# A routing spread over other steps, a preparation with three output buffers, and fewer, longer register loads

### What does this kernel compute?

```python
# attention on layernorm(x)
q = x @ Wq.T + bq; k = x @ Wk.T + bk; v = x @ Wv.T + bv      # 16 heads of 8
scores = einsum('bhqd,bhkd->bhqk', q, k) / sqrt(8)           # causal mask
out = einsum('bhqk,bhkd->bhqd', softmax(scores), v) @ Wo.T + bo
x = x + out
# experts on layernorm(x)
gates = sigmoid(xf @ Wg)
vals, idx = top_k(gates, 2); vals = vals / vals.sum(-1)
shared = silu(xf @ Ws1) * (xf @ Ws3) @ Ws2
h = silu(einsum('td,edf->tef', xf, We1)) * einsum('td,edf->tef', xf, We3)
routed = einsum('tef,efd,te->td', h, We2, w)                 # w: vals at idx
x = x + (shared + routed) / 3
```

### Which lines change?

- Register loads: `GROUP` 6 becomes 24.
- Preparation: the low part of the queries moves from GpSimd to VectorE, straight out of PSUM (`low_queries`), and the high part becomes one activation. The parts have three buffers in place of two (`OUT_RING`). SyncE issues half of a group's query loads, a store of four parts, and the other half; ACT issues the key loads of group 0. 26 units of group 0 in place of 23 are woven in, from half-batch 5 on; and before the first scores 12 units of group 1 in place of 18. Group 0 then has one unit in each of its 40 steps.
- Steps of attention: the steps without units are 10, 11, 21, 22, 38 and 39; the turn stands at step 21 (24 in group 0) by itself.
- Routing: project at steps 38 and 39 of r = 1, xT at 38 and 39 of r = 2, logits at step 10 of r = 3; choose, count and rank at steps from (3, 21) to (0, 38), where r = 0 is in the next batch; batch 2 has steps of its own. GpSimd divides, weighs, places and scatters in `route_late` and `route_masks`, behind the split of the maxima, and the scatters of a batch spread over three groups. Of batch 2's scatters six in place of ten are in group 15, with three of batch 1's, and ten in place of six in feed-forward.
- End: the loads of the second result of each token go to ACT's queue.

The diff, cut:

```diff
-LOADS, GROUP = 8, 6
+LOADS, GROUP = 8, 24
...
-LEAD_AT = {6: range(0, 3), 7: range(3, 11), 8: range(11, 23)}
-LEAD = 23
-TURN_AFTER = 2
-NO_UNIT = (10, 11, 24, 25, 38, 39)
...
+LEAD_AT = {5: range(0, 2), 6: range(2, 7), 7: range(7, 14), 8: range(14, 26)}
+LEAD, LEAD_EARLY = 26, 12
+NO_UNIT = (10, 11, 21, 22, 38, 39)
 UNITS_AFTER = [u + 1 - sum(x <= u for x in NO_UNIT) for u in range(NSTEP)]
 
 
-def units_at(t):
-
+def turn_at(n):
+    return 24 if n == 0 else 21
+
+
+def units_at(n, t):
+
+    if n == 0:
+        s = LEAD_EARLY + t
+        return [(1, s) if s < NUNIT else (2, s - NUNIT)]
...
-    if b < B - 2:
-        return {(1, 24): ("project", 2 * b), (1, 30): ("project", 2 * b + 1), (2, 32): ("xT", 2 * b), (2, 38): ("xT", 2 * b + 1),
-                (3, 6): ("logits", b), (3, 34): ("count", b), (3, 38): ("rank", b)}.get(at)
-    return {(1, 24): ("project", 2 * b), (1, 30): ("project", 2 * b + 1), (2, 26): ("xT", 2 * b), (2, 32): ("xT", 2 * b + 1),
-            (2, 38): ("logits", b), (3, 14): ("count", b), (3, 18): ("rank", b)}.get(at)
+    if b == B - 2:
+        uses = {(1, 38): ("project", 2 * b), (1, 39): ("project", 2 * b + 1), (2, 26): ("xT", 2 * b), (2, 32): ("xT", 2 * b + 1),
+                (2, 38): ("logits", b), (3, 14): ("count", b), (3, 18): ("rank", b), (0, 22): ("count", b - 1), (0, 38): ("rank", b - 1)}
+    else:
+        uses = {(1, 38): ("project", 2 * b), (1, 39): ("project", 2 * b + 1), (2, 38): ("xT", 2 * b), (2, 39): ("xT", 2 * b + 1),
+                (3, 10): ("logits", b), (0, 22): ("count", b - 1), (0, 38): ("rank", b - 1)}
+    key = uses.get(at)
+    return key if key and key[1] >= 0 else None
...
-                if dm == 2 and s == TURN_AFTER and n + 1 < NG:
-                    keys.append(("turn", n + 1))
+            if u == turn_at(n) and n + 1 < NG:
+                keys.append(("turn", n + 1))
...
-CHOOSE_AT = (10, 12, 14, 17)
+CHOOSE_AT = ((3, 21), (3, 38), (0, 10), (0, 11))
...
-def fetch_queries(eng, mx, keep, q_parts, n):
+OUT_RING = 3
+
+
+def fetch_queries(eng, mx, keep, q_parts, n, heads=range(GH)):
 
     slot, q_flat = n % 3, q_parts.rearrange("b h r c -> (b h) r c")
-    for h in range(GH):
+    for h in heads:
...
-            fetch_queries(sp, mx, keep, q_parts, 0)
+            fetch_queries(sp, mx, keep, q_parts, 0, (0, 1))
             store_parts(2)
-            fetch_keys(sp, mx, keep, k_parts, 0)
+            fetch_queries(sp, mx, keep, q_parts, 0, (2, 3))
             store_parts(3)
             store_parts(4)
             sp.wait_ge(slot_fill, 4)
-            fetch_queries(sp, mx, keep, q_parts, 1)
+            fetch_queries(sp, mx, keep, q_parts, 1, (0, 1))
             store_parts(5)
+            fetch_queries(sp, mx, keep, q_parts, 1, (2, 3))
+            store_parts(6)
             fetch_keys(sp, mx, keep, k_parts, 1)
-            store_parts(6)
             store_parts(7)
-            for s in range(2):
-                sp.wait_ge(stored[s], STORED * B)
+            for i in range(OUT_RING):
+                sp.wait_ge(stored[i], STORED * len(range(i, 2 * B, OUT_RING)))
...
-            def low_parts(c):
-                b, s = divmod(c, 2)
-                if b > 0:
-                    pool.wait_ge(stored[s], STORED * b)
-                for full, high, low, h_done, l_done in ((qf, qh, ql, qh_done, ql_done), (kf, kh, kl, kh_done, kl_done)):
-                    pool.wait_ge(h_done, c + 1)
-                    nc.gpsimd.tensor_tensor(low[s][:], full[s][:], high[s][:].bitcast(F32), ALU.subtract).then_inc(l_done, 1)
+            def low_keys(c):
+                i = c % OUT_RING
+                if c >= OUT_RING:
+                    pool.wait_ge(stored[i], STORED * (c // OUT_RING))
+                pool.wait_ge(kh_done, c + 1)
+                nc.gpsimd.tensor_tensor(kl[i][:], kf[i][:], kh[i][:].bitcast(F32), ALU.subtract).then_inc(kl_done, 1)
...
+            def low_queries(c):
+                i = c % OUT_RING
+                dve.wait_ge(qh_done, c + 1)
+                if c >= OUT_RING:
+                    dve.wait_ge(stored[i], STORED * (c // OUT_RING))
+                nc.vector.scalar_tensor_tensor(out=ql[i][:], in0=ps_q, scalar=bias_cols[:, 0:1], in1=qh[i][:].bitcast(F32), op0=ALU.add, op1=ALU.subtract).then_inc(ql_done, 1)
...
-            def q_and_k(c):
-                b, s = divmod(c, 2)
-                for full, high, mm, f_done, h_done, mm_done, l_done, col in (
-                        (qf, qh, ps_q, qf_done, qh_done, q_done, ql_done, 0), (kf, kh, ps_k, kf_done, kh_done, k_done, kl_done, 1)):
-                    act.wait_ge(mm_done, c + 1)
-                    if c > 1:
-                        act.wait_ge(l_done, c - 1)
-                    nc.scalar.activation(full[s][:], mm, ACT.Identity, bias=bias_cols[:, col:col + 1]).then_inc(f_done, 1)
-                    act.wait_ge(f_done, c + 1)
-                    if b > 0:
-                        act.wait_ge(stored[s], STORED * b)
-                    nc.scalar.activation(high[s][:], full[s][:], ACT.Copy).then_inc(h_done, 1)
+            def queries(c):
+                i = c % OUT_RING
+                act.wait_ge(q_done, c + 1)
+                if c >= OUT_RING:
+                    act.wait_ge(stored[i], STORED * (c // OUT_RING))
+                    act.wait_ge(ql_done, c - OUT_RING + 1)
+                nc.scalar.activation(qh[i][:], ps_q, ACT.Identity, bias=bias_cols[:, 0:1]).then_inc(qh_done, 1)
+
+            def keys(c):
+                i = c % OUT_RING
+                act.wait_ge(k_done, c + 1)
+                if c >= OUT_RING:
+                    act.wait_ge(stored[i], STORED * (c // OUT_RING))
+                    act.wait_ge(kl_done, c - OUT_RING + 1)
+                nc.scalar.activation(kf[i][:], ps_k, ACT.Identity, bias=bias_cols[:, 1:2]).then_inc(kf_done, 1)
+                act.wait_ge(kf_done, c + 1)
+                nc.scalar.activation(kh[i][:], kf[i][:], ACT.Copy).then_inc(kh_done, 1)
...
+                    queries(c - 1)
+                    keys(c - 1)
+                if c == 4:
+                    for i in range(2):
+                        act.wait_ge(stored[i], STORED)
+                    act.wait_ge(slot_fill, 2)
+                    fetch_keys(act, mx, keep, k_parts, 0)
...
             def route_early(n):
                 b, r = n // GB - 1, n % GB
+                if b >= 0 and r == 2:
+                    root(nc, pool, rt, keep["neg_half"], 2 * b)
+                    if b == B - 2:
+                        root(nc, pool, rt, keep["neg_half"], 2 * b + 1)
+                    else:
+                        normalise(2 * b)
+
+            def route_late(n):
+                b, r = n // GB - 1, n % GB
+                if b > 0 and r == 0:
+                    weigh(nc, pool, rt, b - 1)
                 if b >= 0 and r == 1:
                     divide(nc, pool, rt, 2 * b)
                     divide(nc, pool, rt, 2 * b + 1)
-                if b >= 0 and r == 2:
-                    root(nc, pool, rt, keep["neg_half"], 2 * b)
+                if b > 0 and r == 1:
+                    scatter(nc, pool, rt, b - 1, 0, 3)
+                if 0 <= b < B - 2 and r == 2:
                     root(nc, pool, rt, keep["neg_half"], 2 * b + 1)
-                    if b < B - 2:
-                        normalise(2 * b)
+                    normalise(2 * b + 1)
+                if b > 0 and r == 2:
+                    scatter(nc, pool, rt, b - 1, 11, 13)
                 if b == B - 2 and r == 3:
-                    scatter(nc, pool, rt, b, 0, 7)
-                if b > 0 and r == 0:
-                    pool_places(nc, pool, rt, b - 1)
-                    scatter(nc, pool, rt, b - 1, 0, 3)
-
-            def route_late(n):
-                b, r = n // GB - 1, n % GB
-                if 0 <= b < B - 2 and r == 2:
-                    normalise(2 * b + 1)
-                if 0 <= b < B - 2 and r == 3:
-                    weigh(nc, pool, rt, b)
-                if b > 0 and r == 0:
-                    scatter(nc, pool, rt, b - 1, 3, 5)
-                if b > 0 and r == 1:
-                    scatter(nc, pool, rt, b - 1, 13, 2 * TB)
+                    scatter(nc, pool, rt, b, 0, 2)
 
             def route_masks(n, c):
                 b, r = n // GB - 1, n % GB
-                if b > 0 and r == 0 and c >= 8:
-                    scatter(nc, pool, rt, b - 1, c - 3, c - 2)
-                if b > 0 and r == 1 and c < 4:
-                    scatter(nc, pool, rt, b - 1, 9 + c, 10 + c)
-                if b == B - 2 and r == 3 and 8 <= c < 11:
-                    scatter(nc, pool, rt, b, c - 1, c)
+                if b > 0 and r == 1 and c == 2:
+                    pool_places(nc, pool, rt, b - 1)
+                if b > 0 and r == 1 and c >= 8:
+                    scatter(nc, pool, rt, b - 1, c - 5, c - 4)
+                if b > 0 and r == 2 and c < 4:
+                    scatter(nc, pool, rt, b - 1, 7 + c, 8 + c)
```

(51 more changed lines are left out.)

47 lines of the change are left out of this document (23 added, 24 removed).

### What does the profiler show before the change?

How to read it: one execution, slowest core, us unless ns; L and a number is a source line. 1 busy time by engine, 2 the same in 40 slices (tenths; PEclk the granted TensorE clock), 3 DMA queues, 4 the chain that set the end, 5 groups by cost and what they waited for, 6 DMA issues and landing times. The chain is left out here.

```text
span 799.6 us, 14747 instructions
## 1 busy us (share of the span) xinstructions
PE 681.2 (85%) x4352; PEld 401.8 (50%) x4352; DVE 557.6 (70%) x1853; ACT 455.6 (57%) x1008; POOL 328.0 (41%) x452
## 2 busy tenths in 40 slices
PE   4778999999998999998999999997484788998960
PEld 3555544444443454444453444442384777777750
DVE  3547988998996878998878798732551765555535
ACT  5751278877874767875766675785221345555530
POOL 4971514222222622564622563326236015555550
PEclk9865589999997999999989898998757799999995
DMA  4474102111221211232211222012341112222219
GB/s 143 136 231 146 43 26 51 47 23 36 51 68 44 51 47 33 68 95 57 48 46 33 68 75 73 9 32 64 118 146 48 47 32 75 79 76 78 78 53 306
DMA packets 82942, 59.53 MB, mean 74 GB/s; under 512 B 40256, under 2 KB 69696, under 8 KB 82864
## 3 DMA queue, kind: packets, MB, share of 16 engines
q1 hardware_dynamic: 78416, 49.66, 23.1%
q0 software_dynamic: 4320, 8.92, 3.3%
q10 hardware_dynamic: 128, 0.02, 0.0%
HBM read 32.45 MB, written 23.48 MB: 70 GB/s over the span
## 5 line engine op out<-in xcount | busy, mean ns | idle before, releaser
L1025 ACT ACTIVATE probs<-ps_scores 128x512 f32<-128x512 f32 (+2 forms) x640 | 310.2, 561 | 147.0 <-PE ps_scores L1141 130.8
L232 PE MATMUL ps_max<-k_rows,q_diag 64*128 64x512 f32 (+7 forms) x768 | 238.3, 410 | 14.7 <-DVE row_max L250 5.9
L1141 PE MATMUL ps_scores<-q_diag,k_rows 64*128 64x512 f32 (+2 forms) x640 | 210.8, 436 | 4.9 <-ACT probs L1025 3.4
L253 DVE TENSOR_REDUCE row_max<-ps_max 128x1 f32<-128x512 f32 x256 | 166.9, 684 | 24.9 <-PE ps_max L232 21.2
L1194 PE MATMUL ps_out<-probs,v_one 128*32 128x512 f32 (+3 forms) x1536 | 170.6, 534 | 0.0
L1141 PEld LDWEIGHTS ps_scores<-q_diag,k_rows 64*128 64x128 f32 x640 | 102.9, 197 | 130.4 <-ACT probs L1025 100.1
L926 POOL TENSOR_SCALAR_AFFINE_SELECT probs<-probs 128x512 f32<-128x512 f32 x128 | 81.7, 638 | 209.0 <-ACT probs L1025 208.8
L232 PEld LDWEIGHTS ps_max<-k_rows,q_diag 64*128 64x128 f32 x768 | 122.9, 202 | 78.1 <-DVE row_max L250 45.6
L250 DVE CUSTOM_DVE_ANT_0 masked<-ps_max,mask_bf 128x64 bf16<-128x64 f32 (+7 forms) x256 | 114.6, 452 | 27.1 <-PE ps_max L232 25.3
L250 DVE CUSTOM_DVE_ANT_0 masked<-ps_max,mask_bf,row_max 128x512 bf16<-128x512 f32 (+7 forms) x256 | 131.3, 513 | 0.0
L1349 POOL DMA_INDIRECT y_tok<-y,rows x71 | 68.2, 960 | 91.3 <-DVE y L1425 75.1
(11 more groups left out here) (202 smaller groups left out, 857.6 us busy)
## 6 DMA issues: line engine op xcount, KB each, us to landing
rows<-x_sorted SPq DMA_DIRECT2D x71, 65.0 KB
q_diag<-q_parts SPq DMA_DIRECT2D x64, 72.0 KB
k_rows<-k_parts SPq DMA_DIRECT2D x64, 64.0 KB
spare<-y_tok SPq DMA_DIRECT2D x16, 256.0 KB, 5.8
heads_out<-heads SPq DMA_DIRECT2D x128, 18.0 KB
x_all<-in_L_attn_x SPq DMA_DIRECT2D x4, 512.0 KB
q_parts<-qh SPq DMA_DIRECT2D x8, 256.0 KB, 3.0
k_parts<-kh SPq DMA_DIRECT2D x8, 256.0 KB, 3.1
```

The lines of the kernel that those rows point to most:

```text
L232: ins = nc.tensor.matmul(mx.ps[:, bank, at:at + n], keep["q_diag"][slot][rows, i, :, :].rearrange("p h r -> p (h r)"), keep["k_rows"][slot ...
L253: ins = nc.vector.reduce_max(best, src, AX)
L1025: nc.scalar.activation(probs[:, c % SLOTS_P, h:h + together, 0:w], ps_scores[:, i % 4, 0:together * w].rearrange("p (h w) -> p h w", h=tog ...
L1141: nc.tensor.matmul(out, k_rows[slot][rows, P * j:P * j + P], moving, start=True, stop=True).then_inc(scores_done, 1)
```

### How fast was the old version?

| | us |
|---|---|
| the three runs | 797.62, 802.77, 795.65 |
| their median | 797.62 |
| the profiled execution | 801.6 |
| its span | 799.6 |
| TensorE busy | 681.2 (85%) |
| VectorE busy | 557.6 (70%) |
| ACT busy | 455.6 (57%) |
| GpSimd busy | 328.0 (41%) |

### What happened to the run time?

| | before | after |
|---|---|---|
| median of four runs, us | 800.19 | 774.08 |
| lowest to highest | 795.65 to 806.24 | 773.28 to 775.05 |
| profiled execution, its span | 801.6, 799.6 | 773.28, 771.6 |

What follows compares the result with a forecast made beforehand. TensorE sets the pace, VectorE close behind. Terms -3.5 - 15.5 - 3.5 - 9.5 - 0.5 = -32.5 took the profiled 801.6 us to 769.1; with the runs' median 0.5% lower, 765 us, range 752 to 784.

Steps and rivals of the forecast that it cites:

- Slot loop: Feed-forward's slot loop: three register loads replace twelve, about -9.5 us, bounds -11 and -2.
- The price of the loads: Slot loop: 0.26 us per access, four numbers together being one access; 24 numbers cost 1.6 us, 23 cost 2.1.
- rival B: Slot loop: register loads cost per number, 4.7 us for 24, so 7.6 us less won: 773 us; chance 0.10.
- A: Attention with routing: the clock falls as before, so 8.9 us are not won: 774 us; chance 0.16.
- C: Preparation: queues are only re-dealt and the barrier comes 6.5 us later: 772 us; chance 0.06.
- Attention: Groups 6 to 14: 6.6 us less idle and 8.9 less from low clock, -15.5 us, between -3.6 and -27.
- D: Attention: all low-clock stretches go, with the waits before them, 11.5 us more won: 754 us; chance 0.07.
- E: Groups 6 to 14: clock falls at each step without units, 33.70 us a group, slower: 808 us; chance 0.05.
- Preparation: Before first scores: fewer units, -6.2 us, group 0 pays +2.5, barrier unchanged; about -3.5, bounds -7 and +3.
- Group 15 and feed-forward: Spreading group 15's scatters: -3.5 us, between 0 and -5.6; four more scatters at feed-forward's start cost nothing.
- The cover: Feed-forward's start: added scatters hide beside roots for which GpSimd waits on VectorE; without it they cost 5 us.
- End: Kernel's end: half of the result loads on ACT's queue, -0.5 us, between -1.5 and +1, DMA engines being 0.88 busy.

Runs made afterwards that it cites:

- the control: The changed kernel run again with no edit, in the second set of experiments: 777.35 us, ratio 0.963 to the kernel before; slot loop 122.6 us.
- the bunched kernel: The changed kernel with seven scatters of batch 2 back to back in group 15 again, and six in feed-forward: 787.39 us, ratio 0.975.

### Why was the prediction right, and where it was off?

**Slot loop: the step that failed.** The price of the loads was about right: 1.6, 1.6 and 2.1 us were predicted, 1.80, 1.63 and 2.34 measured, and rival B (4.7 us) falls. (Two slips in the working changed nothing. A, B and C in one come to 788, still under 789.6. And as worded, "four numbers from a multiple of four on" would make six that begin at 6 three accesses and not six; the price fits if the fours are counted from a load's own first number.) The Trainium skill gives about 200 ns for each register, in bulk too (page "Runtime: NRT & Kernel Launch", section "Instruction fetch mechanics"); that would be 4.8 us for 24. The 1.63 and 1.80 here, for numbers that lie in SBUF, don't agree with it.

What failed is the sentence before the price: I read all 14.8 us of idle by issue as the loads, and took the time between them as the loop's own pace. The 14.8 add up two things that overlap, the idle time of TensorE's weight loads and that of its matmuls. TensorE's waits in the loop before:

```profile
PEld ps_ffn L1585 <- issue: 12.9, 18, 1.6
...
PE ps_ffn L1585 <- DVE rows_lo L1412: 4.3, 4, 1.3
...
PE ps_ffn L1585 <- DVE hid L1418: 2.6, 3, 1.2
PE ps_ffn L1594 <- DVE hid L1418: 2.1, 5, 0.7
PE ps_ffn L1585 <- issue: 1.9, 5, 1.0
```

By the intervals, the slots with loads stood 12.3 us over the pace before and 3.3 after: 9.0 won, near the 9.5. But the others rose from 4.0 to 10.8 (15.6 in the control). The loop's own pace is 107 us with the new loads, and the slots' scatters on GpSimd add 10 to 15 to it; with loads of six, much of that fell into the loads' pauses. Removing one pause let the other show. The kernel before had signs of it: its 71 scatters of 0.96 us make 68.2 us of the loop, and TensorE's waits there named VectorE's rows_lo (4.3 us) and hid (4.7 us) beside the 1.9 put down to issue. I did not ask what else ended in those pauses. That the total still lies inside the range is due to the other parts.

**Attention: right in size and by its terms.** Idle time fell by 13.6 - 6.9 = 6.7 us (predicted 6.6), low clock by 40.8 - 18.7 = 22.1 us, worth 11.0 (predicted 8.9); together 17.7 of the 18.0. But the third stretch goes on behind the sixteenth turn, and the +2.1 of the table's next row is its second half, 5.1 us at half clock (0.83 there, 1.00 before). Counted whole, low clock fell by 40.8 - 23.9 = 16.9 us, worth 8.5, with about 23 us said to be left, and the part won 15.9 for the predicted 15.5. The falls behind projections went, those behind logits stayed, as said; so A and D fall. E falls: the mean interval is 28.7 us, far from 32.6. Two terms were left out that nearly cancel, and that they do is luck: the clean group fell from 25.50 to 24.60 us, 8 us over nine groups, and the groups with routing lost about as much again. That they lost it because VectorE, busy 25.8 of 27.0 us, now does routing in whole steps fits the rows but is not shown.

**Preparation: right, with one bound missed.** The hold ended at 41.36 (41.5 was said), the units ahead of the first scores shrank as counted, and the barrier came 1.7 us later, not at the same time, so the first scores won 4.1 us and not 6.2. In the control the barrier stood at 72.3 instead: "about the same" is all that can be said. C falls. Group 0 paid 1.9 for the predicted 2.5. That start to seventh turn still won 5.5 comes from groups 1 to 4, 0.8 us each, which the sum did not have.

**Group 15 and feed-forward.** -4.7 for -3.5, and the bunched kernel shows the cause. The cover that I gave the scatters left to feed-forward held for GpSimd: ahead of its first root it waits 1.5 us for VectorE, before 10.2. It didn't hold at the end of group 15: singles behind the last masks make TensorE wait twice, 2.5 us, which the -4.7 already contains, and the wait at the barrier behind them is 6.0 us for 5.1. The rest of the +2.0 from there to the first slot, which I had put at 0, isn't traced; it is +4.9 in the control. Both lie inside the stated 5.

**End.** -1.7 for -0.5. The second chunk's add no longer waits 2.81 us; two later waits of 0.46 and 0.34 us are left. That is past the stated -1.5. I had taken the DMA engines' 0.88 for the bound; yet SyncE's 16 loads of results, issued over 8.70 us before, are now eight on SyncE in 3.93 and eight on ACT in 4.03, and the second chunk came in time. The row as a whole is less sure: it took 27.4 to 30.6 us in the changed kernels that scatter the slots. VectorE's waits that are left:

```profile
757.97 0.69 DVE L1499 TENSOR_TENSOR x_all<-x_all,spare 128x512 f32<-128x512 f32 x1 [0.46 <-DMA spare<-y_tok]
759.00 0.69 DVE L1502 TENSOR_TENSOR x_all<-x_all,spare 128x512 f32<-128x512 f32 x1 [0.34 <-DMA spare<-y_tok]
```

### What carries over to other kernels?

Before a pause is priced as a gain, ask what else ends inside it: a loop may have two causes of waiting that overlap, and taking away the one that shows in the trace brings out the other. Compare the loop's intervals with and without the pause, and not a sum of idle times of two queues that overlap. Look where a stretch ends before its time is booked to a stage. A signal that arrives late is seen by comparing the end of the producer with the start of an idle consumer, and then by asking which third engine is busy exactly in between. A control on the same chip, compared by stages, tells more than the total when a few us of clock come and go elsewhere.

### What did the runs show that I had not expected?

Some of TensorE's signals reach ACT and VectorE late, by 0.3 to 1.8 us in the slots, when they fall into a scatter that GpSimd is issuing (0.96 us each); with no scatter none of 71 slots had a late one, and the loop fell from 122.6 to 107.3 us. Most signals that fall into a scatter aren't late, and what decides is open. Ahead of the slots, where 16 scatters follow one another, TensorE waits 16.0 and 15.3 us for VectorE's sums in two profiles of the changed kernel (10.2 and 6.0 at most in one piece), and 8.3 with the scatters paced (5.1 at most). The cause there is the same, and the delays are longer: in the first profile a down-projection ended at 583.74, while the scatters ran, its increment came only at 594.72, 2.5 us behind the end of the last scatter, and VectorE and then TensorE started:

```profile
594.75 0.42 DVE L1437 SCALAR_TENSOR_TENSOR x_all<-ps_ffn,x_all 128x256 f32<-128x256 f32 x1 [5.73 <-DMA k_parts<-kl]
...
595.32 2.05 PE L1599 MATMUL ps_ffn<-shared_down,hid 128*128 128x128 f32 x8 [10.16 <-DVE x_all L1437]
```

Signals from ACT to VectorE weren't late in the changed kernel.

Two executions of the same changed kernel had their low clock at the same places of the program but for one: behind the logits of group 11 (400.2 us in one, 392.8 in the other) and in group 14 (485.6 and 481.6), while behind the logits of group 7 it fell in the first alone (284.2).
